# Moving the masked rows' buffers to 256 bytes (modulo 512) from the keys in SBUF, with two spare tensors that shift the prologue's weights

### What does this kernel compute?

```python
# N = 4096 rows, D = 256, float32; scale = 1/16
x_bar = jnp.mean(x, axis=0, keepdims=True)
lQ, lK, lV = masked_x @ Wlq, x @ Wlk, x @ Wlv + blv
gQ, gK, gV = masked_x @ Wgq, x_bar @ Wgk, x_bar @ Wgv + bgv
es, eV = masked_x @ Wes, masked_x @ Wev + bev
local_scores = jnp.where(adj, lQ @ lK.T * scale, -1e9)
global_scores = gQ @ gK.T * scale
max_score = max(row max of local_scores, global_scores, es)
le, ge, ee = exp(local_scores - max_score), exp(global_scores - max_score), exp(es - max_score)
denom = sum(le, axis=-1) + ge + ee
res = le / denom @ lV + ge / denom * gV + ee / denom * eV
out = layernorm(x + jnp.maximum(res, masked_x), axis=-1)
```

### Which lines change?

It allocates the two `parts` tensors (6 floats a partition each) after `score` instead of ahead of `mt_hi`, and adds two tensors that nothing uses, of 256 and 384 bytes a partition, among those of the prologue. No instruction is added or removed, and none has another shape. By the tensors' sizes, each rounded up to 32 bytes, the byte offsets in a partition modulo 512 are:

| tensor | role in the matmuls | before | after |
|---|---|---|---|
| `kt_hi`, `kt_lo`, `val` | moving, main part | 0 | 0 |
| `mt_hi`, `mt_lo` | weights, scores | 320 | 256 |
| `pt_hi`, `pt_lo` | weights, values | 320 | 320 |
| `score` | not in matmuls but for the ends | 320 | 256 |
| `x_in`, `xs_hi`, `xs_lo` | prologue, both roles | 320 | 256 |
| `a_hi`, `a_lo` | weights, keys of the prologue | 320 | 0 |
| `wv_hi`, `wv_lo` | moving, values of the prologue | 320 | 384 |

```diff
         tops = [sb(f"tops{k}", [P, 2 + BLOCKS], F32) for k in range(2)]
-        parts = [sb(f"parts{k}", [P, PIECES + 2], F32) for k in range(2)]
         mt_hi = [sb(f"mt_hi{k}", [P, C, P], F32R) for k in range(2)]
         mt_lo = [sb(f"mt_lo{k}", [P, C, P], F32R) for k in range(2)]
...
         xs_lo = [sb(f"xs_lo{k}", [P, C, KEYS], F32R, prep) for k in range(2)]
+        sb("apart1", [P, 64], F32, prep)
         raw = {k: sb(f"raw_{k}", [P, C, D], F32, prep) for k in ("wlq", "wlk", "wlv")}
         wk_t = sb("wk_t", [P, C, D], F32, prep)
         a_hi = sb("a_hi", [P, C, D], F32R, prep)
         a_lo = sb("a_lo", [P, C, D], F32R, prep)
+        sb("apart2", [P, 96], F32, prep)
         wv_hi = sb("wv_hi", [P, C, D], F32R, prep)
...
         score = [sb(f"score{k}", [P, N], F32) for k in range(2)]
+        parts = [sb(f"parts{k}", [P, PIECES + 2], F32) for k in range(2)]
         own = sb("own", [P, D], F32)
```

### What does the profiler show before the change?

One profiled execution on the slowest core, in us unless ns is written; L12 is line 12 of the kernel. 1 busy time (PEld: TensorE's weight loads), 2 busy tenths in 40 slices (PEclk: granted clock), 3 DMA queues, 4 the chain that ended last, 5 costly groups with the idle time before them and its releaser, 6 DMA issues.

```text
span 815.4 us, 16980 instructions
## 1 busy us (share of the span) xinstructions
PE 799.1 (98%) x5206; PEld 721.7 (89%) x5206; DVE 658.9 (81%) x1383; ACT 339.1 (42%) x594; POOL 253.4 (31%) x295
## 2 busy tenths in 40 slices
PE   7999999999999999999999999999999999999995
PEld 7897899999999999999999999998999999999984
DVE  3778878888888888888888888888888888888874
ACT  2441533444444443344444433344444444344451
POOL 0004233333232333333332333333332233333310
PEclk9999999999999999999999999999999999999998
DMA  8212688787879798787879798787878788887943
GB/s 226 77 51 53 176 254 237 218 246 209 236 211 243 206 253 252 223 235 213 237 209 244 199 254 251 222 238 220 227 212 239 219 231 251 235 238 225 252 128 110
DMA packets 154405, 172.42 MB, mean 211 GB/s; under 512 B 46992, under 2 KB 130064, under 8 KB 154384
## 3 DMA queue, kind: packets, MB, share of 16 engines
q1 hardware_dynamic: 154384, 172.15, 75.5%
HBM read 101.84 MB, written 70.25 MB: 211 GB/s over the span
## 4 chain that ended last, share of the span: by engine, by line
PE 93%; DVE 3%; DMA 2%; issue 1%; ACT 1%; SPq 1%; POOL 0%; POOLq 0%; DVEq 0%; ACTq 0%
PE ps L488 30%; PE ps L489 30%; PE ps L490 30%; DMA spare<-turned 1%; PE ps L510 1%; SPq L345 1%; DVE turned L918 0%; DVE v_sum L804 0%; PE ps L502 0%; DMA score<-spare 0%; DVE score L887 0%; ACT val L676 0%; ACT score L711 0%; PE ps L577 0%; ACT xs_hi L671 0%
## 5 line engine op out<-in xcount | busy, mean ns | idle before, releaser
L722 ACT ACTIVATE pt_hi<-score 128x512 fp32r<-128x512 f32 x252 | 158.8, 631 | 329.3 <-PE ps L490 254.1
L428 POOL TENSOR_SCALAR score<-adj_in 128x1024 f32<-128x1024 uint8 x128 | 135.6, 1059 | 509.7 <-DVE pt_lo L925 399.7
L488 PE MATMUL ps<-val,pt_hi 128*128 128x256 f32 x1024 | 286.1, 279 | 5.5 <-DVE pt_lo L925 5.2
L489 PE MATMUL ps<-val,pt_hi 128*128 128x256 f32 x1024 | 283.9, 277 | 0.0
L490 PE MATMUL ps<-val,pt_lo 128*128 128x256 f32 x1024 | 283.8, 277 | 0.0
L887 DVE CUSTOM_DVE_ANT_0 score<-ps,score 128x512 f32<-128x512 f32 x256 | 173.4, 678 | 85.4 <-PE ps L490 83.5
L488 PEld LDWEIGHTS ps<-val,pt_hi 128*128 128x128 f32 x1024 | 192.8, 188 | 19.0 <-DVE pt_lo L925 7.5
L489 PEld LDWEIGHTS ps<-val,pt_hi 128*128 128x128 f32 x1024 | 193.1, 189 | 10.8
L489 PE MATMUL ps<-kt_lo,mt_hi 128*128 128x512 f32 x512 | 202.4, 395 | 0.0
L490 PE MATMUL ps<-kt_hi,mt_lo 128*128 128x512 f32 x512 | 202.4, 395 | 0.0
L488 PE MATMUL ps<-kt_hi,mt_hi 128*128 128x512 f32 x512 | 201.7, 394 | 0.2 <-DVE mt_lo L768 0.2
(11 more groups left out here) (98 smaller groups left out, 576.8 us busy)
## 6 DMA issues: line engine op xcount, KB each, us to landing
spare<-turned SPq DMA_DIRECT2D x126, 512.0 KB, 4.3
score<-spare SPq DMA_DIRECT2D x504, 128.0 KB, 3.8
adj_in<-in_adj_dram SPq DMA_DIRECT2D x64, 256.0 KB, 3.5
x_in<-in_x_dram SPq DMA_DIRECT2D x8, 512.0 KB, 3.8
m_in<-in_L_gnn_masked_x_dram SPq DMA_DIRECT2D x64, 64.0 KB, 2.9
fin_in<-in_L_gnn_masked_x_dram SPq DMA_DIRECT2D x32, 128.0 KB, 2.4
fin_in<-in_x_dram SPq DMA_DIRECT2D x32, 128.0 KB, 4.5
out_dram<-y SPq DMA_DIRECT2D x32, 128.0 KB, 3.2
```

The lines of the kernel that those rows point to most:

```text
L428: gp.tensor_scalar(score[par][:, cols], adj_in[:, cols], -1.0, MASKED, ALU.add, ALU.mult).then_inc(bias_ready, 1)
L488: pe.matmul(o, w_hi, m_hi, start=start, stop=False, skip_group_check=True)
L489: pe.matmul(o, w_hi, m_lo, start=False, stop=False, skip_group_check=True)
L722: act.activation(by_squares(pt_hi[g % 2][:]), transposed(i, par, g, by_tensor_engine(i, par, g)), ACT.Copy).then_inc(pt_hi_ready, 1)
```

### How fast was the old version?

| what | before |
|---|---|
| median of 3 runs | 816.64 us |
| the profiled execution, its own time | 817.23 us |
| its span in the profile | 815.4 us |
| TensorE matmuls busy | 799.1 us (98%) |
| VectorE busy | 658.9 us (81%) |
| ScalarE busy | 339.1 us (42%) |
| GpSimd busy | 253.4 us (31%) |
| mean granted TensorE clock | 0.995 |

### What was predicted before the run?

TensorE was taken to bound the kernel; 9 us from the scores and perhaps 1 us from the prologue, of which 7 us were taken because 256 might be no better than 320, gave 809.5 us, range 797 to 821.

### What happened to the run time?

Run time went up by 0.8%.

| what | before | after |
|---|---|---|
| median | 816.71 us (4 runs) | 823.12 us (4 runs) |
| ratio, with 95% interval | | 1.008 (1.0067 to 1.0094) |
| the profiled execution: its own time, its span | 817.23, 815.4 us | 822.98, 821.2 us |
| six score matmuls, mean of 240 groups | 1395.6 ns | 1387.1 ns |
| twelve value matmuls, mean of 240 groups | 1369.9 ns | 1405.9 ns |

The change made the kernel slower by 6.4 us. The scores, whose weights moved, became faster. The value matmuls became slower, although `val`, `pt_hi` and `pt_lo` kept their addresses: the 64 bytes that `parts` gives up ahead of `mt_hi` come back ahead of `own`.

The account below looks back on a forecast made before the run.

Parts of the forecast that it names:

- TensorE sets the time: Main part: matmuls start back to back with no wait, TensorE has 93% of the chain, so time follows distance between starts.
- the scores: Main part: 1536 score matmuls, all on the path, might fall from 233 to 227 ns each, saving 9 us.
- the prologue: Before the main part: 192 value matmuls faster by up to 7 ns, partly hidden behind VectorE's splits, perhaps 1 us more.
- the 6 ns in the sum: Main part: address effect of about 6 ns a matmul, taken over 1536 score matmuls as 9 us.
- The path to the slower side: Main part: at 256 weight loads meet the keys' stream more often, scores 233 to 239 ns, 826 us; slower had 0.24.
- The hint that the forecast leaned on: Trace before: prologue values at equal offsets took 120 ns, against 113 ns at offset 320, suggesting pace depends on both addresses.

### Why was the prediction wrong?

**Right: TensorE sets the time.** It was forecast that the time follows the distance between starts of matmuls. TensorE has 93% of the chain after the change as before it, and the 7.1 us that were added over 30 of the 32 tiles all lie between such starts.

**Right in sign, too large: the scores.** It was forecast that the 1536 score matmuls fall from 233 to 227 ns and save 9 us, of which 7 us were taken for the whole. They fell to 231 ns (1387.1 against 1395.6 ns for six) and saved 2.0 us in 240 of their 256 groups: 1.4 ns a matmul in place of the 6 ns in the sum. The 227 ns came from the prologue's keys, of which one half took 227 ns and the other 232 ns at the same offset; the better half was taken for the effect of the offset.

**Too small to see: the prologue.** It was forecast to give 1 us. Its value matmuls went from 123.3 to 122.2 ns each over a block, some 0.2 us for all 192 of them. The first score matmul started at 65.4 to 66.2 us in the three traces with the prologue's tensors in their old places, and at 64.9 to 66.0 us in the five with them moved.

**Wrong, and the main cause of the slowdown: the values were left out.** The sum had no term for the 3072 value matmuls of the main part, since none of their operands moves by the change. Their groups of twelve went from 1369.9 to 1405.9 ns, +8.6 us in 240 groups. They have two modes, about 1366 and 1413 ns, with the same operands: 222 of 240 groups were fast before, 33 after. With the masked rows alone moved by 64 bytes the kernel took 823.2 us against 815.76 us for the kernel before on that chip, with all else moved and the masked rows at their old offset 815.32 us. So the offset of the masked rows, which are weights of the scores and of the six matmuls with `we` but not of the values, sets the mode in which the values run.

**Shown and not shown.** Shown: the offset acts by way of what precedes the values. The slow distances lie between value matmuls alone, while no masked rows are being loaded. In the kernel before, with nothing changed, a whole tile ran slow and turned fast at the six matmuls of another shape that come once a tile; after the change, the first values behind those matmuls are fast and the next are slow. And with TensorE made to wait for the end of its scores ahead of the values, the kernel with the masked rows at 256 was the faster one, 912.99 against 922.39 us. Not shown: what inside TensorE carries the mode, and what makes a single group slow now and then in the kernel before. Not shown either is that 512 bytes are the period: only 256 and 320 were tried, and moves by 4096 and 64512 bytes, which changed nothing, are multiples of 1024 too. That weight loads of one matmul meet the stream of another at a place that depends on both addresses would fit, but no run here isolates it. The page "TensorE: Matmul & The Clock Gate" of the Trainium skill says in "Step-by-step: what each phase is for" that "Loading the next tile's weights doesn't steal SBUF read bandwidth from the running matmul." No run here measures the bandwidth; the runs show that the address of weights alone changes the pace: 64 bytes in the place of the masked rows, moved alone, cost 0.9% of the kernel (823.20 against 815.76 us).

**The path to the slower side was another.** Slower was given a chance of 0.24, by score matmuls of 239 ns and 826 us. The time came out near that for a different reason: the scores got faster and the values slower. The hint that the forecast leaned on, 120 ns for the prologue's values at equal offsets against 113 ns in the main part, was read as a law of the offset. The same trace had groups of values at 118 ns and at 113 ns with the same offsets, in two neighbouring tiles; a look at a second stretch would have shown it. That the time fell near the 826 us of that path is luck: no run had score matmuls of 239 ns.

### What carries over to other kernels?

When matmuls run back to back and an address moves, sum the distances between starts by kind of matmul over many tiles, also for the kinds that were not touched; one slot can be in another mode than the rest. Here a slot is the scores of one block of keys and the values of another. A placement tuned for one kind (scores 8.5 ns faster a group) can cost its neighbours more (values 36.0 ns slower), so the placements of both sets of weights are to be chosen together and measured as a whole. Any change to tensors allocated early shifts all that follow, so two versions of a kernel are compared fairly only if such offsets are the same or known.

### What did the runs show of the hardware?

- Value matmuls of 256 columns had distances of 113 to 114 ns or of 118 ns with the same operands. With their weights 64 bytes lower (256 bytes from `val` modulo 512, not 320) they had 119 ns beside masked rows at 320 and 120 ns beside masked rows at 256. The score matmuls of 512 columns had 231 to 234 ns. The columns alone are 107 and 213 ns at the granted 2.4 GHz. The Trainium skill, "TensorE: Matmul & The Clock Gate", section "Back-to-back issue gap", gives 262 and 518 cycles for these widths, as the gap between isolated matmuls, which is 109 and 216 ns at 2.4 GHz; the traces of this case are above that in the mean at every placement tried, by 4 ns at best for 256 columns and by 15 for 512.
- The mode lasts over many groups: eight groups of one tile in a row were slow in the kernel before, and after the group of `we` (six matmuls of 258 columns, once a tile) the next eight were fast.
- A wait of TensorE for its own last matmul, once a slot, cost 107 us (922.39 against 815.76 us), 0.42 us in each of 256 slots, with the masked rows at 320, and 90 us (912.99 against 823.20 us) with them at 256.
